# A two-layer gated cross-attention kernel: deviations of the second layer's first chunks between the gathers, clears and the last sum on VectorE, first transposes inside the heavy part

**Profiler page.** How to read it: one execution, slowest core, us unless ns; L and a number is a source line. 1 busy time by engine, 2 the same in 40 slices (tenths; PEclk the granted TensorE clock), 3 DMA queues, 4 the chain that set the end, 5 groups by cost and what they waited for, 6 DMA issues and landing times.

```text
span 734.2 us, 11600 instructions
## 1 busy us (share of the span) xinstructions
PE 571.0 (78%) x3151; PEld 328.6 (45%) x3151; DVE 518.3 (71%) x1742; ACT 373.6 (51%) x811; POOL 452.5 (62%) x540
## 2 busy tenths in 40 slices
PE   4779999985866549996876999999856777677764
PEld 3325455543643336885523545444423434334432
DVE  2768887756768875132361767764569999999997
ACT  2647677632434400322345777757575555555553
POOL 2805555634777777757472565643247878888875
PEclk9989999999978859998997999999989999999996
DMA  8800000000000001211000000000000010010011
GB/s 287 319 1 1 1 1 1 1 8 1 2 1 0 1 4 42 69 46 31 27 15 1 1 0 1 1 1 2 1 0 1 0 35 24 0 58 0 21 37 57
DMA packets 15825, 20.27 MB, mean 28 GB/s; under 512 B 2296, under 2 KB 14108, under 8 KB 15520
## 3 DMA queue, kind: packets, MB, share of 16 engines
q1 hardware_dynamic: 11688, 16.20, 6.5%
q0 software_dynamic: 3072, 2.13, 1.0%
q10 hardware_dynamic: 1016, 1.33, 0.5%
HBM read 16.47 MB, written 9.45 MB: 35 GB/s over the span
## 4 chain that ended last, share of the span: by engine, by line
PE 42%; DVE 36%; issue 9%; ACT 6%; POOL 5%; DMA 1%; DVEq 0%; SPq 0%; ACTq 0%; POOLq 0%
DVE arena L1247 13%; DVE arena L1242 11%; PE bank L1417 6%; PE bank L1494 5%; PE bank L1478 4%; PE bank L1483 3%; PE bank L1460 3%; POOL big L480 3%; PE bank L1616 2%; PE bank L1604 2%; PE bank L1411 2%; DVE max L921 2%; PE bank L1706 2%; PE bank L1695 2%; PE bank L1430 1%
## 5 line engine op out<-in xcount | busy, mean ns | idle before, releaser
L921 DVE TENSOR_REDUCE max<-bank 128x8 bf16<-128x512 f32 x128 | 79.0, 679 | 0.8 <-PE bank L1430 0.8
L1247 DVE MATCH_REPLACE8 arena<-arena 128x256 f32<-128x256 f32 x192 | 76.2, 400 | 0.0
L1242 DVE MAX8 arena<-arena 128x8 f32<-128x256 f32 x192 | 70.5, 404 | 0.0
L1417 PE MATMUL bank<-arena,kvqo 128*128 128x512 f32 x128 | 63.1, 618 | 2.9 <-ACT arena L648 1.9
L1494 PE MATMUL bank<-kvqo,arena 128*128 128x256 f32 x256 | 61.8, 386 | 1.7 <-DVE arena L932 1.7
L639 ACT ACTIVATE arena<-x,shift,rstd 128x256 f32 (+1 forms) x64 | 33.2, 589 | 53.2 <-POOL shift L395 53.1
L459 POOL TENSOR_SCALAR arena<-big,logit 128x1024 bf16<-128x1024 f32 x16 | 45.2, 2842 | 18.4 <-PE bank L1626 15.7
L833 ACT ACTIVATE arena<-arena,minus_top 128x256 f32<-128x256 f32 x64 | 29.0, 500 | 53.4 <-DVE arena L1247 53.4
L1783 PE MATMUL bank<-gate_all,arena 128*128 128x256 f32 x128 | 43.3, 469 | 15.1 <-ACT arena L826 15.1
L532 POOL TENSOR_TENSOR arena<-arena 128x512 f32<-128x512 f32 x31 | 39.3, 1268 | 22.4 <-ACT arena L833 22.4
L1494 PEld LDWEIGHTS bank<-kvqo,arena 128*128 128x128 f32 x256 | 47.1, 190 | 11.6 <-issue 5.6
(11 more groups left out here) (251 smaller groups left out, 1530.7 us busy)
## 6 DMA issues: line engine op xcount, KB each, us to landing
x<-in_x SPq DMA_DIRECT2D x1, 3072.0 KB, 22.6
out<-x SPq DMA_DIRECT2D x3, 1024.0 KB, 4.4
heavy_w<-in_heavy_w SPq DMA_DIRECT2D x1, 2048.0 KB, 11.4
arena<-rows_in SPq DMA_DIRECT2D x4, 257.0 KB, 2.8
x<-in_x SPq DMA_DIRECT2D x2, 512.0 KB, 9.5
kvqo<-in_kvqo SPq DMA_DIRECT2D x2, 512.0 KB, 9.2
kvqo<-in_kvqo SPq DMA_DIRECT2D x1, 1024.0 KB, 13.4
rows_out<-arena SPq DMA_DIRECT2D x4, 256.0 KB, 2.2
```

Source lines behind the costliest of these rows:

```text
L921: dve.tensor_reduce(max16[:, t, :, 2 * m:2 * m + 2], quad[j % 4][:, :].rearrange("p (i r k) -> p i r k", i=4, r=2), AX_X, ALU.max).then_in ...
L1242: dve.max(top8[:, r, br, :], source).then_inc(top_step, 1)
L1247: dve.match_replace(work[e][:, cols], top8[:, r, br, :], source, FOUND).then_inc(top_step, 1)
L1417: mm = pe.matmul(front[m][:, :], Wq[l][:, k, m * P:(m + 1) * P], hT[:, k, :], start=(k == 0), stop=(k == KH - 1))
```

**Old kernel.**

| what | value |
|---|---|
| median of 3 runs | 736.81 us (735.18 to 737.52) |
| profiled execution, its own time | 736.02 us |
| span of the profiled execution | 734.2 us |
| TensorE busy in the span | 571.0 us (78%) |
| VectorE (DVE) busy | 518.3 us (71%) |
| GpSimd (POOL) busy | 452.5 us (62%) |
| ScalarE (ACT) busy | 373.6 us (51%) |
| heavy part's last batches and the seam to the second attention | about 322 to 392 us of the span |

**Reference program.**

```
x = x + tanh(g_xattn[0]) * xattn0(layernorm(x), ctx)     # 16 heads, 64 keys, causal
x = x + tanh(g_ffn[0])   * ffn0(layernorm(x))
x = x + tanh(g_xattn[1]) * xattn1(layernorm(x), ctx)     # 16 heads, 64 keys
x = x + tanh(g_ffn[1])   * ffn1(layernorm(x))            # two top-32 gated branches

def ffn0(x):
    light = gelu(rms_norm(x) @ w1_light + b1) @ w2_light + b2       # every token, 128 hidden
    s = x @ routing_token                                          # 50 steps of coordinate descent
    sel = top_k(scores(s), 256)                                    # 256 of 1024 tokens of a batch
    heavy = (gelu(rms_norm(x[sel]) @ w1_heavy + b1) @ w2_heavy + b2) * sel_scores   # 1024 hidden
    return light + scatter(heavy, sel)
```

**Modification.** GpSimd no longer clears the gather buffers between batches nor adds batch 3; VectorE does both (clear, and add_heavy of the last batch after the first pair of chunks). GpSimd scales the output bias before the gathers and forms the deviations of chunk 0 between the two halves of batch 1's gathers, of chunk 1 behind them, and of chunk 2 between the gathers of batches 2 and 3. VectorE takes the statistics of chunks 1 and 2 inside the heavy part. TensorE transposes chunk 0 ahead of the second matmuls of the last heavy batch; ScalarE copies it out and normalizes chunk 1 there.

```diff
--- before.py
+++ after.py
@@ -284,6 +284,7 @@
         picked_in, stored = sem("picked_in"), sem("stored")
         gathered = [sem(f"gathered{b}") for b in range(BATCH)]
         heavy_room = sem("heavy_room")
+        cleared, picked_read = sem("cleared"), sem("picked_read")
         heavy_T, heavy_Tsb, heavy_h, heavy_g, heavy_o, heavy_done, mixed = (
             sem(n) for n in ("heavy_T", "heavy_Tsb", "heavy_h", "heavy_g", "heavy_o", "heavy_done", "mixed"))
         S = [{n: sem(f"{n}_{l}") for n in names} for l in range(2)]
@@ -459,13 +460,10 @@
                     pool.tensor_scalar(larger16[k % 4], logit_rows[:, k // 8, :], logit[:, k:k + 1], None,
                                        ALU.is_lt).then_inc(compared[0], 1)
 
-                def clear(i):
-                    step.did(pool.memset(heavy_rows[i][:, :, :], 0.0))
                 for n in range(2):
                     pool.wait_ge(compared[n], TILES // 2)
                 for i in range(2):
-                    clear(i)
-                step.settle()
+                    pool.memset(heavy_rows[i][:, :, :], 0.0).then_inc(cleared, 1)
                 keys16(S[1], range(BATCH))
                 pool.wait_ge(slot_ready, 1)
                 for b in range(BATCH):
@@ -474,26 +472,24 @@
                                                 normed[:, t, :], None, bounds_check=ROUTED - 1,
                                                 oob_is_err=False).then_inc(scattered[b], 16)
 
-                def gather(b):
+                def gather(b, tiles=range(8)):
                     pool.wait_ge(stored, 16 * (b + 1))
-                    for t in range(8 * b, 8 * b + 8):
-                        pool.indirect_dma_start(heavy_rows[b % 2][:, t - 8 * b, :], None, rows_out[b],
-                                                bass.IndirectOffsetOnAxis(ap=slot[:, t:t + 1], axis=0),
+                    pool.wait_ge(cleared, b + 1 if b >= 2 else 2)
+                    for t in tiles:
+                        pool.indirect_dma_start(heavy_rows[b % 2][:, t, :], None, rows_out[b],
+                                                bass.IndirectOffsetOnAxis(ap=slot[:, 8 * b + t:8 * b + t + 1], axis=0),
                                                 bounds_check=ROUTED - 1, oob_is_err=False).then_inc(gathered[b], 16)
 
+                gate_out_bias(1)
                 pool.wait_ge(light_added, 2 * CHUNKS)
-                for b in range(BATCH - 1):
-                    gather(b)
-                    if b == 1:
-                        row_rstd(S[1], 1)
-                    if b < 2:
-                        pool.wait_ge(mixed, b + 1)
-                        clear(b)
-                        step.settle()
+                gather(0)
+                gather(1, range(4))
+                row_rstd(S[1], 1)
+                gather(1, range(4, 8))
                 row_rstd(S[1], 2)
-                gather(BATCH - 1)
-                pool.wait_ge(gathered[BATCH - 1], 16 * 8)
-                pool.tensor_tensor(x[:, TILES - 8:, :], x[:, TILES - 8:, :], heavy_rows[1][:, :, :], ALU.add).then_inc(mixed, 1)
+                gather(2)
+                row_rstd(S[1], 3)
+                gather(3)
 
             def gate_norm():
 
@@ -571,10 +567,12 @@
                     keys16(s, range(1))
                     row_rstd(s, 2)
                     keys16(s, range(1, BATCH))
-                gate_out_bias(l)
+                if l == 0:
+                    gate_out_bias(l)
                 for c in range(2):
                     add_out_bias(s, c)
-                row_rstd(s, 3)
+                if l == 0:
+                    row_rstd(s, 3)
                 for c in range(1, CHUNKS - 2):
                     row_rstd(s, c + 3)
                     add_out_bias(s, c + 1)
@@ -773,6 +771,9 @@
                     heavy(b)
                 normalize(S[1], 0, 0)
                 heavy(BATCH - 1)
+                act.wait_ge(picked_read, 1)
+                evac_hT(S[1], 0)
+                normalize(S[1], 4, 1)
 
             step = Chain(act, act_step)
             for l in range(2):
@@ -783,12 +784,12 @@
                 if l == 0:
                     normalize(s, 0, 0)
                     keys(s, l)
-                if l == 1:
-                    act.wait_ge(heavy_done, BATCH + FIRST)
-                evac_hT(s, 0)
+                if l == 0:
+                    evac_hT(s, 0)
                 for m in range(KH):
                     evac_q(s, l, 0, 0, m)
-                normalize(s, 4, 1)
+                if l == 0:
+                    normalize(s, 4, 1)
                 evac_hT(s, 1)
                 if l == 0:
                     tanh_gates()
@@ -798,6 +799,7 @@
                 evac_q(s, l, 1, 1, 1)
                 if l == 1:
                     act.wait_ge(mixed, 3)
+                    act.wait_ge(stored, 16 * BATCH)
                 with act.Fori(0, BATCH - 1) as b:
                     step.enter(b, 4)
                     for e in range(2):
@@ -966,9 +968,10 @@
 
             def chunk_step(s, l, c, e, b, ahead, nxt, before):
 
-                if ahead and e == 0 and s is S[1]:
-                    dve.wait_ge(mixed, b + 2)
-                if ahead:
+                early = s is S[1] and isinstance(c, int) and c == 0
+                if ahead and not early:
+                    if e == 0 and s is S[1]:
+                        dve.wait_ge(mixed, b + 2)
                     row_stats_of(s, c * 4 + 8, c + 2, step)
                 if before and nxt:
                     queries_low(s, l, c + 1, 1 - e, 1)
@@ -1169,6 +1172,11 @@
                 dve.wait_ge(gathered[b], 16 * 8)
                 dve.tensor_tensor(x[:, 8 * b:8 * b + 8, :], x[:, 8 * b:8 * b + 8, :], heavy_rows[b % 2][:, :, :],
                                   ALU.add).then_inc(mixed, 1)
+
+            def clear(b):
+
+                dve.wait_ge(mixed, b + 1)
+                dve.memset(heavy_rows[b][:, :, :], 0.0).then_inc(cleared, 1)
 
             def copy_picked(b):
 
@@ -1324,10 +1332,16 @@
                     add_heavy(0)
                     dve.wait_ge(mixed, 1)
                     row_stats_of(s, 0, 0, step)
+                    clear(0)
                     copy_picked(3)
                     save_heavy(2)
                     gate_picked(3)
+                    dve.sem_inc(picked_read, 1)
+                    row_stats_of(s, 4, 1, step)
                     add_heavy(1)
+                    dve.wait_ge(mixed, 2)
+                    row_stats_of(s, 8, 2, step)
+                    clear(1)
                     save_heavy(3)
                     add_heavy(2)
                 if l == 0:
@@ -1337,8 +1351,8 @@
                     values(s, l)
                 if l == 0:
                     dve.wait_ge(x_in[1], 16)
-                row_stats_of(s, 4, 1, step)
                 if l == 0:
+                    row_stats_of(s, 4, 1, step)
                     key_pairs(s)
                 for m in range(KH):
                     queries_low(s, l, 0, 0, m)
@@ -1363,6 +1377,8 @@
                 chunk_pair(0, True, True)
                 if l == 0:
                     gate_ffn0()
+                else:
+                    add_heavy(BATCH - 1)
                 with dve.Fori(1, BATCH - 1) as b:
                     step.enter(b - 1, 8 + (16 if l == 0 else 8))
                     chunk_pair(b, True, False)
@@ -1697,6 +1713,9 @@
                         mm.then_inc(heavy_h, 1)
                     if b + 1 < BATCH:
                         transpose_picked(b + 1)
+                    else:
+                        pe.wait_ge(S[1]["k_low"], KH)
+                        transpose_h(S[1], 0)
                     pe.wait_ge(heavy_done, b + FIRST)
                     for j in range(2):
                         out = YB[:, j * DIM:(j + 1) * DIM]
@@ -1719,9 +1738,9 @@
                 if l == 0:
                     project_keys(s, l)
                     project_values(s, l, range(2))
-                pe.wait_ge(s["k_low"], KH)
-                transpose_h(s, 0)
                 if l == 0:
+                    pe.wait_ge(s["k_low"], KH)
+                    transpose_h(s, 0)
                     project_values(s, l, range(2, BATCH))
                 pe.wait_ge(attn_w_in[l], 16)
                 for m in range(KH):
```

**Effect.** New time over old: 0.9858, so faster.

| | before | after |
|---|---|---|
| median, us | 737.16 (735.18 to 738.12) | 726.45 (725.04 to 727.87) |
| span of the profiled execution, us | 734.2 | 723.2 |
| TensorE (PE) busy, us | 571.0 | 573.7 |
| VectorE (DVE) busy, us | 518.3 | 529.2 |
| GpSimd (POOL) busy, us | 452.5 | 448.2 |

Ratio of after to before: 0.9858, with a 95% interval of 0.9825 to 0.9891. The kernel became faster by 10.7 us. The medians are of four executions of each kernel; the first three of the kernel before gave the 736.81 us above.

What follows compares the result with a forecast made beforehand. The prediction took waits to bound the seam between the routed feed-forward part and the second attention layer, every engine standing in turn. Terms 7 + 2 + 1.5 + 8 - 2 gave 16.5 us, hence 720 us, range 714 to 728.

Steps and rivals of the forecast that it cites:

- the forecast 16.5 us: Whole kernel: net gain summed as 7 + 2 + 1.5 + 8 - 2, with nothing behind hiding it.
- The stall of 7.0 us in the last heavy batch goes: Last heavy batch: clears on VectorE and deviations after four gathers free ScalarE in time, so TensorE's 7.0 us stand goes.
- Transposes and copies moved into the heavy part give 2 us: Before the queries: first chunk's transposes and copies (1.33 us of waiting) move; VectorE still adds batch 2; counted 2 us.
- The statistics leave the space before the row maxima, 1.5 us: Before the row maxima: the deviations' statistics, 1.4 us, and their aggregation leave, gaining about 1.5 us.
- The 8.0 us before the third chunk's transposes go: Second attention layer: forming the deviation before the last gather removes TensorE's 8.0 us idle before these transposes, gaining 8 us.
- The last sum on VectorE costs 2 us: Attention loop: VectorE takes the last sum from GpSimd, 2.28 us by its sum of batch 2, counted as minus 2.

**Why the prediction was right in direction and too large in size.**

The main cause of the measured outcome: the kernel got 10.7 us faster (737.16 to 726.45 us) because the deviations that ScalarE and, through it, TensorE wait for no longer stand behind GpSimd's clears, eight gathers and last sum; two stalls of TensorE, 7.02 us in the last heavy batch and 8.04 us before the third chunk's transposes, are gone. It did not get the forecast 16.5 us because two VectorE operations, the scaling of the output weights and the sum of batch 3, now run beside GpSimd's bias additions and wait until those end, and because that sum now costs VectorE time in the attention loop. With the bias additions held behind the scaling of the output weights alone, the kernel took 720.81 us; with the sum of batch 3 back on GpSimd, which leaves the scaling free and takes the sum out of VectorE's loop, it took 715.86 us.

That 726.45 us lies inside the forecast range of 714 to 728 us is in part luck: the largest loss was in no term of the sum, and gains larger than forecast at both stalls made up for some of it.

- **The stall of 7.0 us in the last heavy batch goes.** Right. The last heavy save came 8.1 us earlier relative to the save before it, somewhat more than the stall, since the matmuls no longer run in step with ScalarE and the first transposes moved ahead of the second half only cost 0.9 us there. With the first deviation put back behind all eight gathers, 4.4 us of the 8.1 us came back; the clears were not put back in any run, so their part is read from the trace alone.
- **Transposes and copies moved into the heavy part give 2 us.** Too high. The projections gained 2.4 us more, but VectorE then stood 3.95 us until the rows of batch 2 had landed, and 2.9 us of the lead were lost. Behind the heavy part the limit had moved from TensorE to GpSimd's gathers. With the first deviation put back behind all eight gathers (717.79 us, against 715.86 us without; sum on GpSimd in both), the heavy part ended 4.9 us later and the row maxima only 2.7 us later: the wait for batch 2 had hidden the rest.
- **The statistics leave the space before the row maxima, 1.5 us.** They left, and the row maxima follow the scaling of the output weights 1.8 us sooner. But the gain did not show, because that scaling, in the same space, grew from 0.61 to 4.69 us. This wait was missing from the forecast, and it is the largest error. GpSimd's bias additions, 4.65 us, used to run after the sum on GpSimd and now started 0.25 us before that scaling. Held back, they let it take 0.48 us, and the stretch from the sum of batch 2 to the third chunk's transposes shrank from 24.41 to 19.51 us. From the scaling's start on it was 6.0 us shorter, of which 4.2 us are the scaling itself and 1.8 us TensorE's matmuls, which had run at the lower clock (0.50) behind 3.52 us of idle time; ahead of the scaling it was 1.1 us longer, in an execution in which VectorE had waited 5.04 us for the rows of batch 2 instead of 3.95 us.
- **The 8.0 us before the third chunk's transposes go.** Right: the lead grew by 7.35 us from the second chunk's row maxima to the transposes and by 1.8 us more behind them, where in the kernel before the matmuls had run at the lower clock (0.50) after that idle time. The reason given, a deviation formed ahead of the last gather, was one of two that each suffice while the rest of the change stays. With the sum on GpSimd and the deviation early there was no idle time before the transposes; with the sum on VectorE and the deviation late again there was none either; with both put back TensorE waited for ScalarE again, 2.21 us, behind another 3.22 us that came from the scaling waiting for GpSimd's sum, and the kernel took 725.76 us. So the move of the sum to VectorE was not needed for this gain. The wait came back only in part: counted from the last heavy save, the deviation was ready 2.6 us sooner than in the kernel before, since the last gather, which no longer waits for the second chunk's statistics, began after 3.9 us instead of 7.6 us, and TensorE itself came 3.2 us later. The forecast counted these statistics only as work of VectorE.
- **The last sum on VectorE costs 2 us.** This term was mis-sized. By the landmarks of the two traces it cost 4.0 us. The sum took 3.87 us instead of 2.29 us, because GpSimd's addition of the last bias still had 1.7 us to run when it came; with that addition held back it took 2.28 us and the stretch to the end of the span was 2.4 us shorter. The rest is the sum's own work, in a loop where VectorE's row maxima hold up TensorE.

That a gathered row's landing, or the clock by itself, made the scaling slow is ruled out: with only GpSimd's additions moved, the scaling was short and the kernel 5.6 us faster, and with the sum on GpSimd the scaling took 0.48 us from 367.94 us while the last rows were landing, until 369.11 us.

The Trainium skill, "SBUF — State Buffer", section "SBUF: two separate sides", says that VectorE and GpSimd share one pair of ports to SBUF as an exclusive lock for a whole instruction, which a VectorE operation needs when it runs in a 2-port mode or, against a GpSimd operation that reads SBUF, has two SBUF inputs. The traces agree: the scaling ended 0.29 us after GpSimd's additions, and the sum of batch 3 took 2.16 us from the moment GpSimd's addition ended, against 2.29 us of a sum alone. That the scaling runs in a 2-port mode is not shown by any run.

The sign of it stood in the trace of the kernel before: GpSimd's last step of the first chunk's deviation, a product of four columns, took 2.02 us from 341.32 us, beside VectorE's sum of batch 1 (340.99 to 343.28 us), and 0.20 us elsewhere.

What stays open: the wait for batch 2 (3.95 us) was not removed in any run, so what it still costs was not measured; and the run with the third deviation late gave times in two pairs 4 us apart, and the one with the sum on GpSimd one time 8 us above the other three, which one trace of each does not explain. The clears, the second chunk's early statistics and the transposes moved into the heavy part were put back in no run, so their shares of the gain are not measured one by one.

**What to carry to other kernels.**

When work moves between VectorE and GpSimd, list which SBUF-to-SBUF operations of the two will now overlap, not only how long each takes: a scaling of 0.6 us became 4.7 us because two additions of the other engine, back to back, started 0.25 us before it. Ordering the off-path engine behind the short operation on the path, by one wait on a semaphore that is already there, gave 5.6 us here. And where two changes each remove the same stall, test them apart: the one that put work on the busier engine was not needed.

**What the runs showed of the hardware that was not expected.**

The waiting goes both ways. In the kernel after, one gather's issue and the last step of a deviation on GpSimd were held by VectorE's sums (timeline; VectorE's sums run from 325.31 to 327.60 and from 354.81 to 357.10 us):

```profile
325.75 2.73 POOL L479 DMA_INDIRECT big<-rows_out,slot  x1 [0.30 <-issue]
...
354.99 2.17 POOL L396 TENSOR_TENSOR shift<-minus_mean,rstd 128x4 f32<-128x4 f32 x1
```

The issue took 2.73 us against 1.00 us of its neighbours, the product of four columns 2.17 us against 0.20 us. VectorE's row maxima out of PSUM (4.86 us without and 4.88 us with GpSimd's sum beside them) and GpSimd's gathers beside VectorE's clear (1.00 us each) were not slowed. Where two bias additions of GpSimd followed each other without a gap, the scaling waited for both (4.65 us), not for the one that ran when it came. That is no rule: where GpSimd's sum of batch 3 ran first and the same additions followed it without a gap, the scaling waited for the sum alone (4.39 us), and the additions then took 4.83 us. Nor does every operation of GpSimd hold a sum up: the step of a deviation before the product (L394, 353.87 to 354.92 us) was running when the sum of batch 2 came at 354.81 us, and that sum took its 2.29 us.
